# First attention of a gated two-layer block: two parts of the mask move from products of their own into unused rows of the position products

**Profiler page.** How to read it: one execution, slowest core, us unless ns; L and a number is a source line. 1 busy time by engine, 2 the same in 40 slices (tenths; PEclk the granted TensorE clock), 3 DMA queues, 4 the chain that set the end, 5 groups by cost and what they waited for, 6 DMA issues and landing times. The chain is left out here.

```text
span 1029.8 us, 32528 instructions
## 1 busy us (share of the span) xinstructions
PE 827.6 (80%) x12147; PEld 676.0 (66%) x12147; DVE 662.5 (64%) x1989; ACT 432.1 (42%) x727; POOL 350.6 (34%) x471
## 2 busy tenths in 40 slices
PE   1884997998989889729889989987888777677891
PEld 1553886877868778516576567666588776676781
DVE  6773775766757657565686899989475754314424
ACT  2442453543534435413435446535353544233450
POOL 4563000000000000012121144554245588746671
PEclk9997999999989989858888899899798899689997
DMA  8689454453535435149999990000222244347664
GB/s 230 214 304 286 126 138 120 124 130 107 143 101 128 125 101 144 47 150 136 134 132 189 136 122 18 19 14 19 70 75 80 86 132 136 108 122 209 188 170 135
DMA packets 127296, 132.55 MB, mean 129 GB/s; under 512 B 14221, under 2 KB 98322, under 8 KB 127024
## 3 DMA queue, kind: packets, MB, share of 16 engines
q1 hardware_dynamic: 122608, 122.09, 51.9%
q0 software_dynamic: 4544, 8.44, 2.4%
HBM read 75.27 MB, written 56.10 MB: 128 GB/s over the span
## 5 line engine op out<-in xcount | busy, mean ns | idle before, releaser
L766 ACT ACTIVATE probs<-psum 128x1024 f32<-128x1024 f32 x64 | 129.1, 2017 | 97.5 <-PE psum L855 97.5
L1341 ACT ACTIVATE hE<-psum,w 128x128 f32<-128x128 f32 x312 | 88.9, 368 | 157.5 <-PE psum L1824 157.5
L830 PE MATMUL psum<-q_stack,window 128*128 128x16 bf16 x4096 | 132.4, 192 | 0.1
L830 PEld LDWEIGHTS psum<-q_stack,window 128*128 128x128 bf16 x4096 | 126.5, 100 | 0.3 <-issue 0.2
L1808 PE MATMUL psum<-sums,hE 128*128 128x128 f32 x624 | 95.8, 301 | 27.0 <-DVE xe L1626 23.2
L1232 POOL DMA_INDIRECT y_rows<-y,y_at x78 | 80.4, 1031 | 91.2 <-DVE y L1616 76.1
L1808 PEld LDWEIGHTS psum<-sums,hE 128*128 128x128 f32 x624 | 84.0, 209 | 33.7 <-issue 16.4
L820 PEld LDWEIGHTS psum<-q_content,k_stack 128*128 128x128 bf16 x2048 | 82.4, 101 | 32.7 <-issue 11.8
L747 POOL COPY v_now<-V_all 128x128 f32 (+1 forms) x64 | 18.7, 293 | 241.8 <-PE psum L846 241.8
L1824 PE MATMUL psum<-xe,w 128*128 128x128 f32 x624 | 92.9, 297 | 9.8 <-issue 5.4
L1824 PEld LDWEIGHTS psum<-xe,w 128*128 128x128 f32 x624 | 85.5, 212 | 13.1 <-issue 11.4
(11 more groups left out here) (246 smaller groups left out, 1592.9 us busy)
## 6 DMA issues: line engine op xcount, KB each, us to landing
sums<-w2e SPq DMA_DIRECT2D x78, 256.0 KB, 2.7
x_rows<-RT SPq DMA_DIRECT2D x2, 8256.0 KB, 75.7
k_stack<-k_scratch SPq DMA_DIRECT2D x64, 192.0 KB, 3.4
os_scratch<-o_sum SPq DMA_DIRECT2D x64, 128.0 KB, 4.0
k_scratch<-k_part SPq DMA_DIRECT2D x8, 768.0 KB, 4.2
q_stack<-q_scratch SPq DMA_DIRECT2D x64, 96.0 KB, 2.2
q_content<-q_scratch SPq DMA_DIRECT2D x64, 96.0 KB, 2.7
q_stack<-q_scratch SPq DMA_DIRECT2D x64, 95.9 KB, 2.3
```

The lines of the kernel that those rows point to most:

```text
L766: act.activation(probs[(k + 1) % 2][:, :].rearrange("p (n i) -> p i n", n=BLK), S_ps[(k + 1) % 3].rearrange("p a (i n) -> p (a i) n", n=BL ...
L830: mm = pe.matmul(sv[:, i // 32, i % 32, :], wnd[:, SEQ - 1 - i:SEQ - 1 - i + KEYS], qi[:, i, :], start=False, stop=False, skip_group_check ...
L1341: ins = act.activation(hE[j % 2][:, c, :], hidden(b, j)[:, c * P:(c + 1) * P], ACT.Relu, bias=b1[:, c:c + 1])
```

**Timings so far.**

| what | value |
| --- | --- |
| median of three runs | 1024.84 us |
| the profiled execution, its own time | 1031.57 us |
| its span | 1029.8 us |
| TensorE busy | 827.6 us (80%) |
| VectorE busy | 662.5 us (64%) |
| GpSimd busy | 350.6 us (34%) |
| 64 position products of a unit, mean of one | 192 ns |
| maxima from PSUM (L795), one | 1240 ns |
| rows of maxima (L788), one | 1221 ns |
| GpSimd copy of a unit's values, 128 f32 elements a partition | 293 ns |
| GpSimd copy of a head's window, 192 bf16 elements a partition | 347 ns |
| `qr` (L570), two SBUF inputs, 512 elements: median, longest | 680, 1234 ns |

**Computes.**

```python
content = einsum('nqhs,nrhs->nhqr', query + content_bias, key_content)
positions = rel_shift(einsum('nqhs,rhs->nhqr', query + position_bias, key_position))
scores = (content + positions) / sqrt(8) + token_mask * -1e9
attn = softmax(scores, axis=3)
out = einsum('nhqr,nrhs->nqhs', attn, value)
```

**Patch.** The first part of the mask stays where it was, in rows 64 to 127 of the content products. The second and third part leave their two products and go into rows 115 and 116 of the position products, where the query side now holds ones. For that the position keys must differ from query to query by more than a shift: they are laid out in full, 64 query indices by 128 keys for each partition (`wide`, two buffers), one copy a head, in three pieces on GpSimd (head 0 on VectorE). Two DMAs a head then put the mask's two parts into their rows, one row each. The mask comes from the host with its queries reversed. The loop body grows from 12 to 24 units. Constants that only serve the reversal, some semaphores that are merged, and buffers that move to another stage are left out of the diff.

```diff
+MASK_ROW = 48 + PARTS
+CHUNKS = ((0, 22), (22, 43), (43, SEQ))
...
-    put("bias_on", (p % 64 >= 48) & (p % 64 < 48 + PARTS))
+    put("bias_on", ((p % 64 >= 48) & (p % 64 < 48 + PARTS)) | ((p >= MASK_ROW) & (p < MASK_ROW + 2)))
...
+        def windows(kp_stack, h, a, b):
+            one = kp_stack[:, h, a:a + KEYS]
+            return bass.AP(tensor=one.tensor, offset=one.offset, ap=[one.ap[0], [1, b - a], [1, KEYS]])
...
-        ROUND = 3 * NBLK
+        ROUND = 6 * NBLK
...
+        def set_mask(sp, b):
+            for part in range(2):
+                sp.dma_start(wide[b][MASK_ROW + part:MASK_ROW + part + 1, :, :],
+                             mask_parts[SEQ * part:SEQ * part + SEQ, :]).then_inc(mask_set[b], 16)
...
                 over_groups(sp, body)
-                sp.wait_ge(kp_stacked, 16 * 18)
                 sp.wait_ge(loaded1, 16)
+                sp.wait_ge(window_ready, 1)
+                set_mask(sp, 0)
...
                 over_groups(dve, body, count)
+                dve.wait_ge(kp_stacked, 16 * 19)
+                dve.tensor_copy(wide[0][:, :, :], windows(kp_stack, 0, 0, SEQ)).then_inc(window_ready, 1)
...
                         load_unit(sp, it, k + 6)
+                    if is_unit(it, k + 4) and (k + 4) % NBLK == 0:
+                        h = head_of(it, k + 4)
+                        sp.wait_ge(window_ready, len(CHUNKS) * h + 1)
+                        set_mask(sp, (k + 4) // NBLK % 2)
...
-                    if is_unit(it, k + 3) and (k + 3) % NBLK == 0:
-                        wait_units(pool, scored, it, k + 2)
-                        carry(pool)
-                        pool.tensor_copy(window[(k + 3) // NBLK % 3][:, :], kp_stack[:, head_of(it, k + 3), :])\
-                            .then_inc(window_ready, 1)
                     if is_unit(it, k + 1):
                         wait_units(pool, values_done, it, k)
                         carry(pool)
                         pool.tensor_copy(v_now[(k + 1) % 2][:, :, 0:S0],
                                          vv[:, (k + 1) % NBLK, :, head_of(it, k + 1), :])\
                             .then_inc(v_staged, 1)
+                    for n, (first, end) in enumerate(CHUNKS):
+                        u = k + 7 - n
+                        if is_unit(it, u) and u % NBLK == 0:
+                            if n == 0:
+                                wait_units(pool, scored, it, u - NBLK)
+                                carry(pool)
+                            pool.tensor_copy(wide[u // NBLK % 2][:, first:end, :],
+                                             windows(kp_stack, head_of(it, u), first, end)).then_inc(window_ready, 1)
...
-                        for a in range(2):
-                            pe.matmul(S_ps[b][:, a, :], mask_parts[:, :], tokens2[:, 512 * a:512 * a + 512],
-                                      start=True, stop=False, skip_group_check=True)
...
                             pe.matmul(sv[:, a, :, n], k_stack[b][:, n * KEYS:(n + 1) * KEYS], qn[:, n, a, :],
-                                      start=False, stop=False, skip_group_check=True)
+                                      start=(n == 0), stop=False, skip_group_check=True)
...
-                        pe.wait_ge(window_ready, head_of(it, k) + 1)
+                        pe.wait_ge(mask_set[k // NBLK % 2], 32 * (ROUND // NBLK // 2 * it + k // NBLK // 2 + 1))
                     for i in range(SEQ):
-                        mm = pe.matmul(sv[:, i // 32, i % 32, :], wnd[:, SEQ - 1 - i:SEQ - 1 - i + KEYS], qi[:, i, :],
+                        mm = pe.matmul(sv[:, i // 32, i % 32, :], wnd[:, SEQ - 1 - i, :], qi[:, i, :],
                                        start=False, stop=False, skip_group_check=True)
```

More of the change, by code:

```diff
@@ L109, in constants @@
     put("ident", np.eye(P))
-    put("same_token", p % SEQ == np.arange(SEQ)[None, :])
+    put("same_token", SEQ - 1 - p % SEQ == np.arange(SEQ)[None, :])
     put("same_seq_tok", p // SEQ == np.arange(8 * HC)[None, :] % 8 // 4)
     put("head_rows", p // S0 == np.arange(H0)[None, :])
-    put("bias_on", (p % 64 >= 48) & (p % 64 < 48 + PARTS))
+    put("bias_on", ((p % 64 >= 48) & (p % 64 < 48 + PARTS)) | ((p >= MASK_ROW) & (p < MASK_ROW + 2)))
     put("minus_upper", -1.0 * (p >= 64))
@@ L235, in tiles @@
             return ap.rearrange("p (t c) -> p t c", t=GT)
+        window_ready = sem("window_ready")
+        mask_set = [sem(f"mask_set{b}") for b in range(2)]
+        def windows(kp_stack, h, a, b):
+            one = kp_stack[:, h, a:a + KEYS]
+            return bass.AP(tensor=one.tensor, offset=one.offset, ap=[one.ap[0], [1, b - a], [1, KEYS]])
         heads_ctx = ExitStack()
@@ L248, in flamingo_kernel @@
         ones_rows = sb("ones_rows", [32 * PARTS, P], BF16, att_ctx)
-        mask_sb = sb("mask_sb", [P, KEYS], stack=att_ctx)
-        neg_mask = sb("neg_mask", [P, KEYS], stack=att_ctx)
         mask_first = sb("mask_first", [P, KEYS], BF16, att_ctx)
-        mask_rest = sb("mask_rest", [P, KEYS], stack=att_ctx)
         mask_second = sb("mask_second", [P, KEYS], BF16, att_ctx)
         mask_parts = sb("mask_parts", [P, KEYS], BF16, att_ctx)
-        tokens2 = sb("tokens2", [P, UTOK], BF16, att_ctx)
+        wide = [sb("wide0", [P, SEQ, KEYS], BF16, att_ctx)]
         q_part = [sb(f"q_part{b}", [P, PARTS, GTOK], BF16, att_ctx) for b in range(2)]
@@ L259, in flamingo_kernel @@
         WT0 = sb("WT0", [P, WEIGHT0_W], stack=proj_ctx)
+        mask_sb = sb("mask_sb", [P, KEYS], stack=proj_ctx)
+        neg_mask = sb("neg_mask", [P, KEYS], stack=proj_ctx)
+        mask_rest = sb("mask_rest", [P, KEYS], stack=proj_ctx)
         c_now = sb("c_now", [P, GT, D], stack=proj_ctx)
@@ L279, in flamingo_kernel @@
         mask_loaded = sem("mask_loaded")
-        mask_ready = sem("mask_ready")
         stack_set = sem("stack_set")
+        set_up = sem("set_up")
         dve_setup = sem("dve_setup")
@@ L291, in flamingo_kernel @@
         xn_p = sem("xn_p")
-        kp_stored = sem("kp_stored")
         kp_stacked = sem("kp_stacked")
@@ L313, in flamingo_kernel @@
         k_stored = [sem(f"k_stored{b}") for b in range(2)]
-        gates_ready = sem("gates_ready")
         def passed_since(eng, sem, value):
@@ L383, in _ @@
                 sp.wait_ge(dve_setup, 4)
-                sp.dma_start(kp_scratch.rearrange("a p r -> p a r"), kp_part[:, :, :]).then_inc(kp_stored, 16)
-                sp.wait_ge(kp_stored, 16)
+                sp.dma_start(kp_scratch.rearrange("a p r -> p a r"), kp_part[:, :, :]).then_inc(kp_stacked, 16)
+                sp.wait_ge(kp_stacked, 16)
                 sp.wait_ge(half_set, 3)
@@ L416, in body @@
                             sp.wait_ge(k_stored[parity], 48 * before)
-                        sp.wait_ge(stack_set, 13)
+                        sp.wait_ge(stack_set, 12)
                         for n in range(3):
@@ L464, in _ @@
                 act.wait_ge(loaded, 48)
-                act.activation(tanh_x[:, :], prm("g_xattn"), ACT.Tanh).then_inc(gates_ready, 1)
-                act.activation(tanh_f[:, :], prm("g_ffn"), ACT.Tanh).then_inc(gates_ready, 1)
+                act.activation(tanh_x[:, :], prm("g_xattn"), ACT.Tanh).then_inc(set_up, 1)
+                act.activation(tanh_f[:, :], prm("g_ffn"), ACT.Tanh).then_inc(set_up, 1)
                 for b in range(3):
@@ L470, in _ @@
                                    .broadcast_to([64, BLK, SEQ]), ACT.Copy).then_inc(stack_set, 1)
-                act.activation(tokens2[:, :].rearrange("p (i n) -> p i n", n=BLK),
-                               cst("same_token").rearrange("p (i o) -> p i o", o=1).broadcast_to([P, SEQ, BLK]),
-                               ACT.Copy).then_inc(stack_set, 1)
                 def front(g):
@@ L535, in _ @@
                                     mask_first[64:P, :].rearrange("p (o r) -> p o r", o=1)
-                                    .broadcast_to([64, BLK, KEYS])).then_inc(mask_ready, 1)
+                                    .broadcast_to([64, BLK, KEYS])).then_inc(set_up, 1)
                 count.step(dve.tensor_tensor(mask_rest[:, :], neg_mask[:, :], mask_first[:, :], ALU.subtract))
@@ L539, in _ @@
                 dve.scalar_tensor_tensor(out=mask_parts[:, :], in0=mask_second[:, :], scalar=cst("minus_upper"),
-                                         in1=mask_rest[:, :], op0=ALU.mult, op1=ALU.add).then_inc(mask_ready, 1)
+                                         in1=mask_rest[:, :], op0=ALU.mult, op1=ALU.add).then_inc(set_up, 1)
                 def norm_stats(g):
@@ L631, in flamingo_kernel @@
         proj_ctx.close()
-        window = [sb(f"window{b}", [P, WIN], BF16, att_ctx) for b in range(3)]
+        wide.append(sb("wide1", [P, SEQ, KEYS], BF16, att_ctx))
         probs = [sb(f"probs{b}", [P, UTOK], stack=att_ctx) for b in range(2)]
@@ L647, in flamingo_kernel @@
         o_sum = [sb(f"o_sum{b}", [P, UTOK // COLS], stack=att_ctx) for b in range(2)]
```

(7 more changed lines are left out.)

**Outcome.** New time over old: 1.0348, so slower.

The changed kernel takes 1061.91 us (median of four runs, 1057.83 to 1067.65) against 1026.64 us of the kernel before on the same chip: the ratio is 1.0348, with a 95% interval of 1.0299 to 1.0397. Forecast were 1060 us.

A forecast was written before the change was run, and what follows sets the result against it. TensorE was taken to bound the first attention almost without a gap (4.5 us a unit, VectorE working 3.6 us). Sum: 1025 - 28 - 14 + 45 + 9 + 27 - 4 = 1060 us, range 1026 to 1095 us.

The forecast's parts named there:

- The mask wait: First attention, at a head's change: mask lands about 5 us after the values start, TensorE stalls 3 us, 15 times: +45 us.
- The lower clock: First attention, behind the mask stalls: some of these stalls lower TensorE's clock: +9 us.
- The copies' hold on VectorE: First attention: GpSimd's copy pieces of about 2.5 us hold back the maxima's chain, about 1.8 us a head: +27 us.
- The two gains: First attention: mask products left out, -28 us, and three fewer jumps back, -14 us; together -42 us.
- The two mask products: First attention, each unit: they stand 0.45 us ahead of the next products, times 64 units: -28 us.
- The jumps back: Attention's loop: three of four go, each 3.25 us of idle and some 1.4 us at the lower clock: -14 us.
- gaps hidden under waits: First attention: fetch gaps hidden under the new waits give back 4 us.

**Why the time was right, and which terms were not.**

**The main cause.** The change makes the kernel 3.5% slower since the two mask DMAs of each head are issued behind the unit's four loads, which wait for the scores of the head before, while TensorE needs them in the very next step. In the profile of the changed kernel TensorE waits 51.1 us for them in 14 waits, and the kernel before has no such wait. The DMAs themselves land 2.7 us after their issue. With each of GpSimd's copies cut to one query index (small copies) and the mask DMAs where the change has them the kernel took 1.0306 of the kernel before, and with the same small copies and no mask DMAs after the first two heads 0.9808: the late mask is worth 0.0498, 51 us of 1025. With the mask DMAs moved ahead of the loads and all else as in the change, 30 of the 35 us of loss went (ratio 1.0045 for 1.0348).

**The mask wait: right.** Forecast were a landing 5 us behind the start of the values and 15 stalls of 3 us, 45 us. The waits end 5.1 to 8.0 us behind the start of the values, 6.2 us in the mean, and 14 waits of 3.65 us are 51 us; the fifteenth stall hides under the loop's jump back. Part of the difference lies in the sync engine: the forecast let the mask land with the last load, whose issue alone takes 0.42 us in ten of the 14 heads and 1.06 to 3.00 us in four. The rest was not traced to a cause.

**The lower clock: right in kind, too small.** 9 us were put down for it. Behind one stall that was followed in the trace the granted clock is 0.50 of full speed, the values take 1.08 us instead of 0.65, and the whole step takes 5.74 us instead of 4.10. In the kernel with small copies, where no copy disturbs that step, it takes 5.1 to 5.8 us. With 1.4 us for each of 14 stalls that is an estimate of 20 us. Part of it is no net loss: in the kernel with small copies and hardly any mask DMAs the clock falls now and then too (0.88 in the mean over the attention), and 51 us is what wait and clock come to together against that kernel. The Trainium skill's page "TensorE: Matmul & The Clock Gate" (section "Part 1: The HAM clock gate") has a gate with two levels, 1.2 and 2.4 GHz, that follows how busy the array is; the values at 1.08 and 0.65 us agree with two levels.

**The copies' hold on VectorE: right, but put in the wrong place.** It was reckoned that a GpSimd copy takes 2.5 us and blocks VectorE's maxima, that one of a head's three copies hides under the mask stall, and that 27 us come of it. The copies take 2.46 us in the mean, and VectorE's work in the attention rose from 226.7 to 271.0 us, all of it in operations that lasted until a copy ended. But two of the three copies run in the stalled step: the first starts as soon as the head that last used its buffer, two heads back, has been scored, and the second right behind it. With the copies made small, the time fell by 0.0042 of the kernel before only, 4 us, which the intervals don't tell from nothing. With the mask on time the same edit is worth 0.0279, 29 us. So the term was sized for a kernel without the late mask; it and the mask wait lie on top of each other and were added. That 27 us comes so close to 29 is in part luck: the forecast had a piece hold the chain by up to 1.6 us and took 1.8 us a head without working it out. It was also too narrow in its kind: it spoke of operations with two SBUF inputs, and 39 of the 44 us lie in casts with one (up to 2.33 us for 0.17 us). An operation with two, of 0.18 us, took 2.29 and 2.34 us in two places; the large one, the rows of maxima of 1.22 us, did not run beside a copy and was never held. The Trainium skill's page "SBUF — State Buffer" (section "Who interferes with whom") names cast and copy among the operations that can take the shared port pair; the trace agrees.

**The two gains: each there, together half.** The two mask products were put at 28 us by their distance of 0.45 us a unit (29 us, reckoned out). Left out of the kernel before, they gave 19 us (ratio 0.9816): the shortest steps fell by the full 0.44 us, to 4.06 us, but the median step is 4.45 us, the weight loads of the transpose wait 16.5 us for VectorE, and the mean clock of the attention is 0.90 and not 0.94. The jumps back were put at 14 us. The long loop body alone gave 20 us (0.9803): the two steps at a jump take some 6.5 us more than two others, and not 4.65 us. The step that failed is the sum of the two, 42 us: the kernel that has both, no late mask and hardly any copies took 0.9808 of the kernel before, 20 us less. Some 7 us of the missing 22 are costs of the change that this kernel keeps, by an estimate: 2.4 us ahead of the attention, where the mask DMAs of head 0 are issued, and 5 us for the mask wait of 3.4 us in head 1 and the slow step behind it. For the rest its trace shows 13 us less TensorE work than with the long body alone in a stage as long, at a mean clock of 0.88 and not 0.95, and with more gaps in TensorE's own instructions. Why the clock falls there and where the gaps come from stays open.

**How the forecast came out at 1060.** It had -42 for the gains, +45 for the mask, +9 for the clock, +27 for the copies and -4 for gaps hidden under waits. The runs, in steps from one kernel to the next, have -20 (gains), +51 (late mask, wait and clock) and +4 (what the copies add to that), by which 1025 becomes 1060. No run priced the -4. Gains too large by 22 us stood against copies too large by 23 us: the direction, the main cause and its size were right, but that 1060 was met to 2 us is luck, two errors of opposite sign.

**What to carry to other kernels.**

When data moves to a DMA that feeds an engine in the next step, look at what is queued ahead of it on the issuing engine and at the wait in front of that; a DMA that lands in 2.7 us made TensorE wait 3.65 us a head here because it stood behind a load that had to wait for other things. Two costs that fall into the same step are not to be added: draw the step, and see which ends last; the smaller one comes out when the larger is mended. And do not add up two savings on one engine at their full size: alone they gave 19 and 20 us here, together 20 us, as more of the engine's own gaps and a lower mean clock took the place of the work.

**What the runs showed of the hardware that was not expected.**

- A loop body of 24 units instead of 12 made the kernel before 20 us faster by itself, as much as leaving the two mask products out (19 us). A jump back cost TensorE 3.2 to 3.7 us of idle there and 4.7 to 5.0 us in the changed kernel and its variants, with one or two steps at the lower clock level behind it.
- Without long waits TensorE fell to the lower clock level for some 7 us (values 1.08 us for 0.65 us), behind a gap of 0.61 us in its instructions; other gaps of 0.57 and 0.67 us in the same trace had no such fall behind them.
- The hold between VectorE and GpSimd goes both ways. A VectorE copy of 2.30 us that had started 0.12 us before made a GpSimd operation take 4.16 us instead of 2.13 us, and a GpSimd copy of 2.43 us made a cast of 0.17 us take 2.33 us. The maxima that VectorE reads from PSUM ran beside such copies in 1.24 us, as before.
- VectorE laid out 8192 bf16 elements a partition in 2.30 us; GpSimd needs 2.53 + 2.43 + 2.43 = 7.39 us for the same.
